# Down projection of a mixture of experts in split fp32r: high and low parts of the last 64 inner columns stacked on 128 partitions

## The chip, the cores and the metric

The kernel runs on one core of one Trainium2 chip. The metric is the device time of one execution in microseconds (us): the median of the runs shown. A profiled execution gives the trace that the rows below are from.

The engines are named as in the profile: PE is TensorE (PEld its weight loads), DVE is VectorE, ACT is ScalarE, POOL is GpSimd, SP issues most DMAs.

## The reference

An audio input of 128 sequences with 375 frames of 64 features is cut into 23 patches of 16 frames each, so there are 2944 tokens of 1024 values. They are normalised, projected to 512 values and normalised again; then come an attention layer and a feed-forward layer, both with a residual. Only the second is touched here. Each token goes through a shared expert, and through the two of eight experts that a router picks for it:

```python
scores = jax.nn.softmax((xf @ gate_w).astype(jnp.float32), axis=-1)
_, sel = jax.lax.top_k(scores + expert_bias[None, :], TOPK)
...
routed_in = xf[token_idx] * top_scores_sorted[:, None]
h = jax.nn.silu(jax.lax.ragged_dot(routed_in, w1, counts)) * jax.lax.ragged_dot(routed_in, w3, counts)
routed_out = jax.lax.ragged_dot(h, w2, counts)
out = jax.nn.silu(xf @ sw1) * (xf @ sw3) @ sw2
out = out.at[token_idx].add(routed_out)
```

The width is 512, the inner width (HID) 448, all in fp32.

## The kernel before

Four stages follow each other, each a block with its own buffers and a barrier at its end: `tokenise`, `attend`, `route_and_share` and `run_experts`. All engines have their own instruction streams, in the order of the code; semaphores join them. Most loops are written for a step that all engines take in turn, with the first steps and the last ones peeled off a hardware loop.

**Products in three parts.** A matrix product of two fp32 tensors is made of three matmuls in fp32r, a rounded format. Each operand is split into a high part (a copy that rounds, by ACT) and a low part (what the rounding left, a subtraction by DVE). High by high, low by high and high by low are added up in PSUM.

**The inner width** of 448 is cut into `MC` = 4 pieces, `HCS` = 128, 128, 128 and 64; `LAST` is 64. For the last piece, gate and up are one matmul group: the up half lies on PSUM partitions 0 to 63, the gate half on 64 to 127, and silu (`gate_of`) moves the latter down to partitions 0 to 63.

**The shared expert** runs in `route_and_share`, over 8 windows of 368 tokens, each with 3 token tiles of 128, 128 and 112. In a window `gate_and_up(v, m)` makes the four pieces of 128 or 64 inner columns (line 1438), ACT applies silu and DVE multiplies (`hidden`), ACT copies to `hid_hi`, DVE subtracts to `hid_lo`, and `down(v, j)` makes the tile's 512 outputs over the four pieces (line 1454): twelve matmuls, three a piece. In windows 0 to 3 the normalising, turning and gating of the next window's tiles is interleaved; `sxt`, the turned input, is loaded from HBM into one buffer there, issued by SP (line 1232) after the gate and up products of the window ahead (at step 4 of 6), and into two buffers for the later windows. The routing is worked out by DVE and POOL beside window 4 and later.

**The routed experts** run in `run_experts`, over 30 blocks of 256 slots. For a block, PE makes gate and up (84 matmuls, line 1880), then eight transposes of the next block's gathered rows (line 1890), and the down products of two halves of 128 slots: for each of the four pieces, three matmuls for either half (line 1902), 24 in all. In the same step ACT and DVE do silu, `hidden` and its parts for this block, and split the next blocks' weights, chunk by chunk: `weights(at, c)` of ACT copies 128 rows of `w13` and `HCS[c]` rows of `w2` to their high parts (lines 1815, 1822) and adds to `w_hi_done`; that of DVE waits for it and subtracts (lines 1928, 1929). Chunks 1 to 3 stand between the pieces of silu, chunk 0 of the block after at the step's end. `rows_high` and `rows_low` (lines 1826, 1943) split the turned rows; PE's next gate and up waits for the latter (`turned_lo`). The last piece's three down matmuls take 64 rows each:

```python
h, hl = hid_hi[0:HCS[c], c, tok], hid_lo[0:HCS[c], c, tok]
for q, (lhs, rhs) in enumerate(((h, w2_hi), (hl, w2_hi), (h, w2_lo))):
    mm = pe.matmul(y_ps[:, half, :], lhs, rhs[0:HCS[c], i, c, :], start=c == 0 and q == 0,
                   stop=c == MC - 1 and q == 2)
```

Of the kernel before, what the change touches and what calls it, by code (L numbers as in the profile page):

```python
# [8 lines left out]
F32 = mybir.dt.float32  # L9
F32R = mybir.dt.float32r  # L10
# [1060 lines left out]
def route_and_share(nc, gate_w, bias, sw1, sw2, sw3, ident, h_sb, normed_t, rows, table, slots, expert_of, out, h_stored):  # L1071

    with ExitStack() as ctx:
        def sb(name, shape, dt=F32):
            return ctx.enter_context(nc.sbuf_tensor(name, shape, dt))
# [55 lines left out]
        gated = sb("gated", [P, 2, WT])  # L1131
        hidden = sb("hidden", [P, 2, WT])
        hid_hi = sb("hid_hi", [P, MC, WT], F32R)
        hid_lo = sb("hid_lo", [P, MC, WT], F32R)

        ht_ps = ctx.enter_context(nc.psum_tensor("fht_ps", [P, KC, P], F32))
        gate_ps = ctx.enter_context(nc.psum_tensor("gate_ps", [P, DIM], F32))
# [198 lines left out]
        def _(act):  # L1336
# [35 lines left out]
            def step(u, i, v):  # L1372
                m = i - 1
                piece = v is not None and 0 <= m < MC
                if piece:
                    silu(v, m)
                if at := back(u, i, TURN):
                    high(at)
                if piece:
                    hidden_high(v, m)  # L1380
                if at := back(u, i, APPLY):
                    normalise(at)

                if known(u) and u == 0 and i >= TPU - 2:
                    if i == TPU - 2:
                        act.wait_ge(w_in, 16 * 5)
                    for c in ((0, 1), (2, 3))[i - (TPU - 2)]:
                        act.copy(w13_hi[:, c, :], raw[:, c, :]).then_inc(w_hi_done, 1)
                if known(u) and u == 1 and i < MC:
                    act.copy(w2_hi[0:HCS[i], i, :], raw2[0:HCS[i], i, :]).then_inc(w_hi_done, 1)  # L1390
            shared_steps(act, step)

# [8 lines left out]
        def _(pe):  # L1401
# [40 lines left out]
            def down(v, j):  # L1442
                R, tok = ROWS[j], slice(j * P, j * P + ROWS[j])
                if not (known(v) and v == 0 and j < 2):

                    pe.wait_ge(h_added, TPW * v + (j == 2))
                if known(v) and v == 0 and j == 0:
                    pe.wait_ge(w_lo_done, KC + MC)
                for c in range(MC):
                    if j == 0:  # L1450
                        pe.wait_ge(hid_lo_done, MC * v + c + 1)
                    h, hl = hid_hi[0:HCS[c], c, tok], hid_lo[0:HCS[c], c, tok]
                    for q, (lhs, rhs) in enumerate(((h, w2_hi), (hl, w2_hi), (h, w2_lo))):
                        mm = pe.matmul(y_ps[0:R, j % 2, :], lhs, rhs[0:HCS[c], c, :], start=c == 0 and q == 0,
                                       stop=c == MC - 1 and q == 2)
                mm.then_inc(y_done, 1)

            def step(u, i, v):
# [36 lines left out]
        def _(dve):  # L1495
# [9 lines left out]

            def hidden_low(v, m):
                dve.wait_ge(hid_hi_done, MC * v + m + 1)
                dve.tensor_tensor(hid_lo[0:HCS[m], m, :], hidden[0:HCS[m], m % 2, :],
                                  hid_hi[0:HCS[m], m, :].bitcast(F32), ALU.subtract).then_inc(hid_lo_done, 1)

            def add(v, j):
# [5 lines left out]
            def step(u, i, v):  # L1517
# [31 lines left out]
                if known(u) and u == 0 and i >= TPU - 2:  # L1549
                    for c in ((0, 1), (2, 3))[i - (TPU - 2)]:  # L1550
                        dve.wait_ge(w_hi_done, c + 1)
                        dve.tensor_tensor(w13_lo[:, c, :], raw[:, c, :], w13_hi[:, c, :].bitcast(F32), ALU.subtract)\
                            .then_inc(w_lo_done, 1)
                if known(u) and u == 1 and i < MC:
                    dve.wait_ge(w_hi_done, KC + i + 1)
                    dve.tensor_tensor(w2_lo[0:HCS[i], i, :], raw2[0:HCS[i], i, :], w2_hi[0:HCS[i], i, :].bitcast(F32),
                                      ALU.subtract).then_inc(w_lo_done, 1)
# [93 lines left out]
def run_experts(nc, w1, w2, w3, ident, rows, table, expert_of, out, h_stored):  # L1651

    with ExitStack() as ctx:
# [20 lines left out]
        gated = sb("egated", [P, 2, SLOTS])  # L1674
        hidden = sb("ehidden", [P, 2, SLOTS])
        hid_hi = sb("ehid_hi", [P, MC, SLOTS], F32R)
        hid_lo = sb("ehid_lo", [P, MC, SLOTS], F32R)
        y = sb("y", [P, HALVES, DIM])
        turnstile = sb("eturnstile", [P, 3])
        xt_ps = ctx.enter_context(nc.psum_tensor("ext_ps", [P, HALVES, KC, P], F32))  # L1680
# [124 lines left out]
        def _(act):  # L1805
            def step(after, front, rear):
                f, r = front and count(front), rear and count(rear)

                def weights(at, c):
# [9 lines left out]
                    if c == 1 and not is_first(at, 2):  # L1819

                        act.wait_ge(y_done, HALVES * (n - 1))
                    act.copy(w2_hi[0:HCS[c], i, c, :], raw2[0:HCS[c], c, :]).then_inc(w_hi_done, 1)  # L1822

                def rows_high(half):
# [39 lines left out]
        def _(pe):  # L1864
            def step(after, front, rear):
# [27 lines left out]
                def down(c):  # L1893
# [3 lines left out]
                    pe.wait_ge(hid_lo_done, MC * r + c + 1)  # L1897
                    for half in range(HALVES):
                        tok = slice(half * P, half * P + P)
                        h, hl = hid_hi[0:HCS[c], c, tok], hid_lo[0:HCS[c], c, tok]  # L1900
                        for q, (lhs, rhs) in enumerate(((h, w2_hi), (hl, w2_hi), (h, w2_lo))):
                            mm = pe.matmul(y_ps[:, half, :], lhs, rhs[0:HCS[c], i, c, :], start=c == 0 and q == 0,  # L1902
                                           stop=c == MC - 1 and q == 2)
                        if c == MC - 1:
                            mm.then_inc(y_done, 1)
                    if c < MC - 1:
                        mm.then_inc(down_done, 1)

# [10 lines left out]

        @block.vector  # L1920
        def _(dve):
            def step(after, front, rear):
                f, r = front and count(front), rear and count(rear)

# [25 lines left out]

                def hidden_low(m):
                    dve.wait_ge(hid_hi_done, MC * r + m + 1)
                    dve.tensor_tensor(hid_lo[0:HCS[m], m, :], hidden[0:HCS[m], m % 2, :],
                                      hid_hi[0:HCS[m], m, :].bitcast(F32), ALU.subtract).then_inc(hid_lo_done, 1)

                for m in range(MC):
# [64 lines left out]
```

## Time and profile before

| | |
|---|---|
| median of 3 runs | 2108.58 us (2108.11 to 2109.59) |
| the profiled execution's own time | 2108.55 us |
| its span, first to last instruction | 2106.9 us |
| mean granted clock of TensorE | 0.968 of full speed |
| PE busy | 1975.6 us, 94% of the span, 12289 matmuls |
| DVE busy | 1215.7 us, 58% |
| ACT busy | 965.2 us, 46% |
| POOL busy | 573.5 us, 27% |
| HBM traffic | 115 GB/s over the span |

The shares are means over four stages with different limits. The shared expert's down products are spread over 1366.0 to 1563.8 us of the span, and the routed experts fill the last quarter, from 1585.2 us (PE's first gate and up matmul there) on. The page's chain of work that ended last is nothing but PE in that quarter: 15% of the span on line 1880, 8% on line 1902, 1% on line 1890. A duration that the trace gives for a matmul overlaps the next one's; the distance between two starts is what one costs.

### The profile page before, as it was taken

To read this page: it belongs to the slowest core of one execution; us is meant where nothing else is said; L and a number is where in the kernel's file an instruction comes from. 1 tells how busy PE (TensorE), PEld (TensorE's weight loads), DVE (VectorE), ACT (ScalarE), POOL (GpSimd) and SP (SyncE) were. 2 spreads that over 40 slices of the span, in tenths; PEclk is the share of its full clock that TensorE was granted. 3 is DMA by queue.
4 is the path that set the end of the run, shared out by engine and by line. 5 is a ranking of instruction groups with operands and counts; after the bars stand their busy time and mean duration, and the time that the engine had idled before them with its cause. 6 is when DMAs were issued, how large, how long until landed. Compare 5 with 4: busy or idle time off the path is not lost. (4 is left out here: it accounts for less than half of the span.)

```text
span 2106.9 us, 37975 instructions
## 1 busy us (share of the span) xinstructions
PE 1975.6 (94%) x12289; PEld 1711.9 (81%) x12289; DVE 1215.7 (58%) x2549; ACT 965.2 (46%) x2078; POOL 573.5 (27%) x910
## 2 busy tenths in 40 slices
PE   5998599999999999999999996699969999999997
PEld 3776488888888888888888885688858888999996
DVE  4998355555555555555555553444426666666663
ACT  2544244444444444445444442432115666666663
POOL 2555111111111111011110111210453555555443
PEclk9999699999999999999999997799989999999999
DMA  4343512021121111111112110765467888888883
GB/s 116 124 144 103 166 47 71 35 70 37 67 70 35 70 43 62 70 35 70 49 55 70 35 41 22 211 192 168 101 142 227 229 227 228 219 222 222 225 224 75
DMA packets 145519, 243.19 MB, mean 115 GB/s; under 512 B 43073, under 2 KB 96513, under 8 KB 140353
## 3 DMA queue, kind: packets, MB, share of 16 engines
q1 hardware_dynamic: 125840, 197.86, 30.9%
q0 software_dynamic: 19632, 44.75, 9.7%
q8 instruction: 25, 0.41, 0.1%
q14 instruction: 22, 0.17, 0.0%
HBM read 189.49 MB, written 53.06 MB: 115 GB/s over the span
## 5 line engine op out<-in xcount | busy, mean ns | idle before, releaser
L610 POOL TENSOR_TENSOR rs<-var,aminus_half 128x4 f32<-128x4 f32 (+2 forms) x128 | 128.9, 1007 | 918.6 <-DVE var L916 918.6
L731 PE MATMUL proj_ps<-aw_hi,hn 128*128 (+2 forms) x768 | 248.7, 405 | 20.7 <-DVE aw_lo L899 17.3
L731 PE MATMUL proj_ps<-aw_hi,o_t 128*128 (+3 forms) x768 | 250.7, 408 | 2.3 <-DVE o_t L951 2.3
L1880 PE MATMUL egu_ps<-ext_hi,ew_hi 128*128 128x256 f32 x840 | 241.9, 288 | 3.1 <-DVE ext_lo L1943 3.1
L1880 PE MATMUL egu_ps<-ext_hi,ew_lo 128*128 128x256 f32 x840 | 238.2, 284 | 0.0
L1880 PE MATMUL egu_ps<-ext_lo,ew_hi 128*128 128x256 f32 x840 | 236.5, 282 | 0.0
L731 PE MATMUL kv_ps<-aw_hi,hn 128*92 (+1 forms) x1024 | 191.3, 285 | 4.2 <-DVE aw_lo L899 4.2
L731 PEld LDWEIGHTS proj_ps<-aw_hi,hn 128*128 128x128 f32 (+1 forms) x768 | 136.4, 186 | 48.0 <-issue 22.0
L1880 PEld LDWEIGHTS egu_ps<-ext_hi,ew_hi 128*128 128x128 f32 x840 | 158.3, 188 | 14.2 <-issue 10.7
L1928 DVE TENSOR_TENSOR ew_lo<-eraw,ew_hi 128x896 fp32r<-128x896 f32 x120 | 130.7, 1089 | 66.6 <-ACT ew_hi L1822 66.6
L633 ACT ACTIVATE e<-turn_ps,other_seq 92x92 f32<-92x92 f32 x512 | 128.4, 329 | 85.8 <-PE turn_ps L731 85.8
L731 PEld LDWEIGHTS proj_ps<-aw_hi,o_t 128*128 128x128 f32 (+1 forms) x768 | 134.8, 185 | 33.4 <-DVE o_t L951 2.6
L1880 PEld LDWEIGHTS egu_ps<-ext_lo,ew_hi 128*128 128x128 f32 x840 | 160.7, 191 | 0.0
L1880 PEld LDWEIGHTS egu_ps<-ext_hi,ew_lo 128*128 128x128 f32 x840 | 158.9, 189 | 0.0
L731 PE MATMUL proj_ps<-aw_lo,hn 128*128 (+3 forms) x384 | 152.4, 397 | 0.0
L731 PE MATMUL proj_ps<-aw_lo,o_t 128*128 (+2 forms) x384 | 152.0, 396 | 0.0
L731 PEld LDWEIGHTS kv_ps<-aw_hi,hn 128*92 128x92 f32 x1024 | 142.4, 160 | 6.0 <-DVE aw_lo L899 4.7
L731 PE MATMUL kv_ps<-aw_lo,hn 128*92 (+1 forms) x512 | 143.7, 281 | 0.0
L907 DVE TENSOR_TENSOR p_lo<-e,p_hi 92x368 fp32r<-92x368 f32 x128 | 68.6, 536 | 128.7 <-ACT p_hi L638 128.7
L683 ACT CAST q_t<-turn_ps 128x512 fp32r<-128x512 f32 (+1 forms) x96 | 54.6, 569 | 184.0 <-PE turn_ps L784 183.9
L971 DVE TENSOR_TENSOR h_sb<-proj_ps,h_sb 128x512 f32 (+3 forms) x96 | 66.1, 688 | 112.7 <-PE proj_ps L731 112.7
L1438 PE MATMUL gu_ps<-sxt,sw_hi 128*128 128x368 f32 x448 | 117.6, 337 | 5.3 <-DMA sxt<-normed_t 5.3
(219 smaller groups left out, 4911.5 us busy)
## 6 DMA issues: line engine op xcount, KB each, us to landing
hn<-normed_t SPq DMA_DIRECT2D x32, 1472.0 KB, 6.9
eraw<-in_L_ffn_w SPq DMA_DIRECT2D x120, 224.0 KB, 2.9
eraw<-in_L_ffn_w SPq DMA_DIRECT2D x120, 192.0 KB, 3.9
eraw<-in_L_ffn_w SPq DMA_DIRECT2D x90, 256.0 KB, 4.5
sxt<-normed_t SPq DMA_DIRECT2D x8, 1472.0 KB, 7.6
normed_t<-ht POOLq DMA_DIRECT2D x16, 512.0 KB, 4.0
normed_t<-fht SPq DMA_DIRECT2D x16, 512.0 KB, 3.8
xin<-in_x SPq DMA_DIRECT2D x16, 460.0 KB
```

What stands on the lines that cost most here:

```text
L610: pool.tensor_tensor(rs[0:R, s, :], var[0:R, s, :], minus_half[0:R, :], ALU.pow)\
L633: one = act.activation(*queries, ACT.Exp, bias=other_seq[:, j:j + 1], scale=float(HD) ** -0.5)
L683: act.copy(q_t[:, 0, :, j * P:j * P + R], turn_ps[:, s % 2, 0:REP * R].rearrange("p (h t) -> p h t", h=REP))\
L731: mm = pe.matmul(out, lhs, rhs, start=start and n == 0, stop=stop and n == len(pairs) - 1)
L907: dve.tensor_tensor(p_lo[:, g % 2, :], e[:, g % 2, :], p_hi[:, g % 2, :].bitcast(F32), ALU.subtract)\
L971: dve.tensor_tensor(tile, proj_ps[0:R, (j + 1) % 2, :], tile, ALU.add).then_inc(h_added, 1)
L1438: mm = pe.matmul(gu_ps[:, m % 2, k, 0:WT], lhs, rhs, start=c == 0 and q == 0, stop=c == KC - 1 and q == 2)
L1880: mm = pe.matmul(gu_ps[:, m, k, :], lhs, rhs[:, i, c, :], start=c == 0 and q == 0, stop=c == KC - 1 and q == 2)
L1928: dve.tensor_tensor(w13_lo[:, i, c], raw[:, c], w13_hi[:, i, c].bitcast(F32), ALU.subtract)
```

## The change

For the last 64 inner columns, the high and the low part of `hidden` no longer lie in two tensors but on top of each other: the high part on partitions 0 to 63 of `hid_hi`, the low part on partitions 64 to 127 of the same columns. The high weights of these 64 rows are written twice, on either half, and the low weights have zeros on the upper half. One matmul over 128 rows then makes high by high and low by high, and a second one high by low, where there were three over 64 rows. This is done in the shared expert and in the routed ones. `hid_lo` has three pieces instead of four. Added are one ACT copy of 64x512 per block (and one in the shared expert), and a DVE memset in either stage.

```diff
-        hid_lo = sb("hid_lo", [P, MC, WT], F32R)
+        hid_lo = sb("hid_lo", [P, MC - 1, WT], F32R)
...
                 if known(u) and u == 1 and i < MC:
+                    if i == MC - 1:
+                        act.copy(w2_hi[LAST:P, i, :], raw2[0:LAST, i, :])
                     act.copy(w2_hi[0:HCS[i], i, :], raw2[0:HCS[i], i, :]).then_inc(w_hi_done, 1)
...
-                    h, hl = hid_hi[0:HCS[c], c, tok], hid_lo[0:HCS[c], c, tok]
+                    if c == MC - 1:
+                        pe.matmul(y_ps[0:R, j % 2, :], hid_hi[:, c, tok], w2_hi[:, c, :], start=False, stop=False)
+                        mm = pe.matmul(y_ps[0:R, j % 2, :], hid_hi[:, c, tok], w2_lo[:, c, :], start=False, stop=True)
+                        continue
+                    h, hl = hid_hi[:, c, tok], hid_lo[:, c, tok]
...
+                low = hid_hi[LAST:P, m, :] if m == MC - 1 else hid_lo[:, m, :]
+                dve.tensor_tensor(low, hidden[0:HCS[m], m % 2, :],
                                   hid_hi[0:HCS[m], m, :].bitcast(F32), ALU.subtract).then_inc(hid_lo_done, 1)
...
+                    if i == MC - 1:
+                        dve.memset(w2_lo[LAST:P, i, :].bitcast(F32), 0.0)
                     dve.wait_ge(w_hi_done, KC + i + 1)
...
-        hid_lo = sb("ehid_lo", [P, MC, SLOTS], F32R)
+        hid_lo = sb("ehid_lo", [P, MC - 1, SLOTS], F32R)
...
+                    if c == MC - 1:
+                        act.copy(w2_hi[LAST:P, i, c, :], raw2[0:LAST, c, :])
                     act.copy(w2_hi[0:HCS[c], i, c, :], raw2[0:HCS[c], c, :]).then_inc(w_hi_done, 1)
...
+                        if c == MC - 1:
+                            pe.matmul(y_ps[:, half, :], hid_hi[:, c, tok], w2_hi[:, i, c, :], start=False, stop=False)
+                            pe.matmul(y_ps[:, half, :], hid_hi[:, c, tok], w2_lo[:, i, c, :], start=False, stop=True)                                .then_inc(y_done, 1)
+                            continue
+                        h, hl = hid_hi[:, c, tok], hid_lo[:, c, tok]
...
+            dve.memset(w2_lo[LAST:P, :, MC - 1, :].bitcast(F32), 0.0)
...
+                    low = hid_hi[LAST:P, m, :] if m == MC - 1 else hid_lo[:, m, :]
+                    dve.tensor_tensor(low, hidden[0:HCS[m], m % 2, :],
                                       hid_hi[0:HCS[m], m, :].bitcast(F32), ALU.subtract).then_inc(hid_lo_done, 1)
```

On PE, a routed block's down products end like this before, with the last full piece's last matmul first and the next block's gate and up behind (`ey_ps` are the down results, `egu_ps` those of gate and up; shapes are those of the result):

```order
L1902 MATMUL ey_ps<-ew_lo,ehid_hi 128x512
L1902 MATMUL ey_ps<-ew_hi,ehid_hi 128x512
L1902 MATMUL ey_ps<-ew_hi,ehid_lo 128x512
L1902 MATMUL ey_ps<-ew_lo,ehid_hi 128x512
L1902 MATMUL ey_ps<-ew_hi,ehid_hi 128x512
L1902 MATMUL ey_ps<-ew_hi,ehid_lo 128x512
L1902 MATMUL ey_ps<-ew_lo,ehid_hi 128x512
L1880 MATMUL egu_ps<-ext_hi,ew_hi 128x256
L1880 MATMUL egu_ps<-ext_hi,ew_lo 128x256
```

The same place in the changed kernel, whose lines are numbered a little higher:

```order
L1916 MATMUL ey_ps<-ew_lo,ehid_hi 128x512
L1911 MATMUL ey_ps<-ew_hi,ehid_hi 128x512
L1912 MATMUL ey_ps<-ew_lo,ehid_hi 128x512
L1911 MATMUL ey_ps<-ew_hi,ehid_hi 128x512
L1912 MATMUL ey_ps<-ew_lo,ehid_hi 128x512
L1890 MATMUL egu_ps<-ext_hi,ew_hi 128x256
L1890 MATMUL egu_ps<-ext_hi,ew_lo 128x256
```

The six matmuls of the last piece have become four, and nothing else has changed its place on PE.

On ACT, the same step between the third silu and the split of the next block's rows stands so before (`egated` is silu's result, `ew_hi` the high weights, `ehid_hi` the high part of hidden, `ext_hi` that of the turned rows):

```order
L1832 ACTIVATE egated<-egu_ps 128x256
L1815 CAST ew_hi<-eraw 128x896
L1822 CAST ew_hi<-eraw 64x512
L1838 CAST ehid_hi<-ehidden 128x256
L1832 ACTIVATE egated<-egu_ps 64x256
L1838 CAST ehid_hi<-ehidden 64x256
L1826 CAST ext_hi<-ext_ps 128x4x128 x2
```

And so in the changed kernel:

```order
L1842 ACTIVATE egated<-egu_ps 128x256
L1823 CAST ew_hi<-eraw 128x896
L1831 CAST ew_hi<-eraw 64x512
L1832 CAST ew_hi<-eraw 64x512
L1848 CAST ehid_hi<-ehidden 128x256
L1842 ACTIVATE egated<-egu_ps 64x256
L1848 CAST ehid_hi<-ehidden 64x256
L1836 CAST ext_hi<-ext_ps 128x4x128 x2
```

One more cast of 64x512 stands ahead of the one that adds to `w_hi_done`; what follows moves back by it.

## Rows read from the trace of the kernel before

**Rows 1.** Chain of waits in one block: start us, us, what

```profile
1621.49 10.27 PE egu_ps L1880 x84
```

**Rows 2.** Windows view, one block: stretch, length, busy PE PEld DVE ACT POOL, clock, DMA, GB/s

```profile
1621.50:1638.45 16.95, 16.95 (x117) 15.29 (x117) 11.60 (x21) 10.60 (x20) 7.82 (x9) 1.00 0.83 227
```

**Rows 3.** Order of time, PE, down matmuls: start us, us, engine, line, operation

```profile
1904.89 0.40 PE L1902 MATMUL ey_ps<-ew_lo,ehid_hi 128*128 128x512 f32 x1
1905.13 0.40 PE L1902 MATMUL ey_ps<-ew_hi,ehid_hi 128*128 128x512 f32 x1
```

**Rows 4.** Order of time, PE, from one block into the next

```profile
1907.71 0.39 PE L1902 MATMUL ey_ps<-ew_lo,ehid_hi 128*128 128x512 f32 x1
1908.03 0.49 PE L1902 MATMUL ey_ps<-ew_hi,ehid_hi 64*128 64x512 f32 x1
1908.37 0.39 PE L1902 MATMUL ey_ps<-ew_hi,ehid_lo 64*128 64x512 f32 x1
...
1909.30 0.39 PE L1902 MATMUL ey_ps<-ew_lo,ehid_hi 64*128 64x512 f32 x1
1909.62 0.39 PE L1880 MATMUL egu_ps<-ext_hi,ew_hi 128*128 128x256 f32 x1
1909.85 0.28 PE L1880 MATMUL egu_ps<-ext_hi,ew_lo 128*128 128x256 f32 x1
```

**Rows 5.** Order of time, PEld and PE, shared expert, window 5

```profile
1509.03 0.18 PEld L1454 LDWEIGHTS y_ps<-sw_hi,hid_hi 64*128 64x128 f32 x1 [0.56 <-DVE hid_lo L1508]
...
1511.89 0.40 PE L1454 MATMUL y_ps<-sw_lo,hid_hi 128*128 128x512 f32 x1
...
1513.11 0.49 PE L1454 MATMUL y_ps<-sw_hi,hid_hi 128*112 128x512 f32 x1
1513.44 0.39 PE L1454 MATMUL y_ps<-sw_hi,hid_lo 128*112 128x512 f32 x1
```

**Rows 6.** Order of time, ACT, in the same block as rows 3

```profile
1896.20 0.93 ACT L1815 CAST ew_hi<-eraw 128x896 fp32r<-128x896 f32 x1
1897.04 0.62 ACT L1822 CAST ew_hi<-eraw 128x512 fp32r<-128x512 f32 x1
1897.55 0.41 ACT L1838 CAST ehid_hi<-ehidden 128x256 fp32r<-128x256 f32 x1
...
1901.61 0.38 ACT L1832 ACTIVATE egated<-egu_ps 128x256 f32<-128x256 f32 x1 [0.84 <-PE egu_ps L1880]
...
1902.72 0.62 ACT L1822 CAST ew_hi<-eraw 64x512 fp32r<-64x512 f32 x1
...
1904.11 0.38 ACT L1832 ACTIVATE egated<-egu_ps 64x256 f32<-64x256 f32 x1
```

**Rows 7.** Order of time, DVE, in the same block

```profile
1903.56 1.08 DVE L1928 TENSOR_TENSOR ew_lo<-eraw,ew_hi 128x896 fp32r<-128x896 f32 x1
...
1906.99 1.29 DVE L1943 TENSOR_TENSOR ext_lo<-ext_ps,ext_hi 128x512 fp32r<-128x512 f32 x2 [0.19 <-ACT ext_hi L1826]
```

**Rows 8.** sxt in windows 1 to 3: issues, first uses; issues' median us to landing

```profile
1368.00 0.71 SPq L1232 DMA_DIRECT2D sxt<-normed_t  x1
...
1378.04 0.41 PE L1438 MATMUL gu_ps<-sxt,sw_hi 128*128 128x368 f32 x1
...
1400.56 0.57 SPq L1232 DMA_DIRECT2D sxt<-normed_t  x1
...
1409.31 0.42 PE L1438 MATMUL gu_ps<-sxt,sw_hi 128*128 128x368 f32 x1
...
1431.53 0.43 SPq L1232 DMA_DIRECT2D sxt<-normed_t  x1
...
1440.55 0.41 PE L1438 MATMUL gu_ps<-sxt,sw_hi 128*128 128x368 f32 x1
...
sxt<-normed_t SPq DMA_DIRECT2D x1, 1472.0 KB, 8.7
...
sxt<-normed_t SPq DMA_DIRECT2D x1, 1472.0 KB, 8.2
```

More of the change, by code:

```diff
@@ L1451, in down @@
                         pe.wait_ge(hid_lo_done, MC * v + c + 1)
-                    h, hl = hid_hi[0:HCS[c], c, tok], hid_lo[0:HCS[c], c, tok]
+                    if c == MC - 1:
[3 more added lines that the diff above has]
+                    h, hl = hid_hi[:, c, tok], hid_lo[:, c, tok]
                     for q, (lhs, rhs) in enumerate(((h, w2_hi), (hl, w2_hi), (h, w2_lo))):
-                        mm = pe.matmul(y_ps[0:R, j % 2, :], lhs, rhs[0:HCS[c], c, :], start=c == 0 and q == 0,
-                                       stop=c == MC - 1 and q == 2)
+                        mm = pe.matmul(y_ps[0:R, j % 2, :], lhs, rhs[:, c, :], start=c == 0 and q == 0, stop=False)
                 mm.then_inc(y_done, 1)
@@ L1507, in hidden_low @@
                 dve.wait_ge(hid_hi_done, MC * v + m + 1)
-                dve.tensor_tensor(hid_lo[0:HCS[m], m, :], hidden[0:HCS[m], m % 2, :],
+                low = hid_hi[LAST:P, m, :] if m == MC - 1 else hid_lo[:, m, :]
+                dve.tensor_tensor(low, hidden[0:HCS[m], m % 2, :],
                                   hid_hi[0:HCS[m], m, :].bitcast(F32), ALU.subtract).then_inc(hid_lo_done, 1)
@@ L1899, in down @@
                         tok = slice(half * P, half * P + P)
-                        h, hl = hid_hi[0:HCS[c], c, tok], hid_lo[0:HCS[c], c, tok]
+                        if c == MC - 1:
[3 more added lines that the diff above has]
+                        h, hl = hid_hi[:, c, tok], hid_lo[:, c, tok]
                         for q, (lhs, rhs) in enumerate(((h, w2_hi), (hl, w2_hi), (h, w2_lo))):
[L1902 to L1905, printed above, removed]
+                            mm = pe.matmul(y_ps[:, half, :], lhs, rhs[:, i, c, :], start=c == 0 and q == 0, stop=False)
                     if c < MC - 1:
@@ L1952, in hidden_low @@
                     dve.wait_ge(hid_hi_done, MC * r + m + 1)
-                    dve.tensor_tensor(hid_lo[0:HCS[m], m, :], hidden[0:HCS[m], m % 2, :],
+                    low = hid_hi[LAST:P, m, :] if m == MC - 1 else hid_lo[:, m, :]
+                    dve.tensor_tensor(low, hidden[0:HCS[m], m % 2, :],
                                       hid_hi[0:HCS[m], m, :].bitcast(F32), ALU.subtract).then_inc(hid_lo_done, 1)
```

## The prediction

> **What bounds the kernel now.** I read the chain of waits first, then the busy time by stretch, then the order of time of the one engine that they name. In the expert stage the chain never leaves TensorE: per block of 256 slots it is 84 gate and up matmuls in 10.27 us, eight transposes and 24 down matmuls, over and over [rows 1]. The windows view of one such block says the same: in 16.95 us PE is busy for 16.95, VectorE for 11.60, ScalarE for 10.60, the clock granted to TensorE is 1.00 and the 16 DMA engines are busy 0.83 of the time [rows 2]. So a block ends when PE has no more to stream, and what PE no longer does there comes off the time, until another engine or the weights' loads end later. A busy PE need not be an efficient one, so the starts of its matmuls are read next: the distance from one start to the next is the price of a matmul, not its duration (neighbours overlap).
>
> Such starts show two things. A down matmul over 128 rows and 512 columns comes 0.24 us after the one ahead, and that pair lies on either side of a wait on hid_lo that was already satisfied: a wait that has nothing to wait for costs nothing [rows 3]. In the last 64 inner columns the pitch within the group is the same, (1909.30 - 1908.37) / 4 = 0.23 us: half the rows save no time. But at its borders PE loses time. The first 64-row matmul comes 0.32 us after the last full one, the second 0.34 after that; the first gate and up matmul of the next block comes 0.32 after the last 64-row one, the second 0.23 after that [rows 4], where 10.27 / 84 = 0.12 is usual [rows 1]. There the weight load of the next matmul isn't pulled ahead of the running one. The shared expert has the same borders, in every token tile: 0.33 us, for instance, from the first matmul after the 64-row group to the second [rows 5].
>
> **What comes off in the expert stage.** From the last full down matmul (1907.71) to the second gate and up matmul of the next block (1909.85) it is 2.14 us now [rows 4]. With two matmuls over 128 rows for each half, all of one shape, the same stretch is five pitches of 0.233 and one of 0.12, 1.29 us. That is 0.85 us a block: 0.47 for the two matmuls left out and 0.38 for two borders. There are 30 blocks; 29 are followed by another: 24.7 us. In the last block the first half's result ends the path (it is copied out while the second half is computed); there 0.32 + 0.34 + 0.23 becomes 0.23 + 0.23, so 0.4 us more.
>
> The border on the way in has no wait between its two matmuls, so it can only be the shape. The one on the way out has a wait as well, on the next block's inputs. I put it down to the shape too, since a satisfied wait is free in rows 3. The Trainium skill (TensorEngine Tiling (Array Packing), Key Properties) says that a change of the tiling mode drains TensorE, which would make both borders a matter of shape; these rows bear it out at the border without a wait, 0.32 us for 0.23. By that rule the sum is the one here; without it the way out keeps its price, the second rival below.
>
> **What is added on the path.** Per block ScalarE makes one more copy of 64x512, the upper half of w2_hi, ahead of the one it makes now. DVE's subtractions for the last weight chunk wait for it, and behind them on DVE stand the last pieces of hidden, and the split of the next block's rows (ext_lo), for which PE's next gate and up matmul waits. ScalarE's start there hangs on PE itself (its third silu waited 0.84 us for PE [rows 6]), so this chain begins anew in every block and can't pile up. A cast of 128x512 holds ScalarE for 0.51 us before the next starts (1897.04 to 1897.55), one of 64x512 lasts 0.62 like it. The second copy then starts at 1902.72 + 0.51 and ends at 1903.85 [rows 6]. DVE, which starts that subtraction at 1903.56 now, starts it 0.33 later with some 0.04 of handing over (an estimate), and ext_lo ends not at 1906.99 + 1.29 = 1908.28 but at 1908.61 [rows 7]. PE meanwhile wants its first gate and up matmul at 1907.71 + 5 x 0.233 = 1908.88, and the load of its weights a pitch earlier, at 1908.64. So the chain that had 1.3 us to spare has 0 to 0.25 left. I take nothing for it, by the nearest row, the same copy unshifted. The low end is nothing as well (PE can't start before it is done with its own work). The other end is a copy as long as the 128x896 one in rows 6, whose successor starts 0.84 us after it: 0.33 more, so 0.1 to 0.35 late, 3 to 10 us over 29 blocks. The high part on partitions 64 to 127 comes from partitions 0 to 63; that a move across partitions is no dearer is seen in silu, which takes its last piece from partitions 64 to 127 in 0.38 us, as long as a full one [rows 6].
>
> In the prologue, before the first block, the same copy stands in the chain that follows the loaded weights, with no PE work over it: 0.5 us, once. The zero rows cost one DVE memset of 64x1024 while the first weights are still under way, and one of 64x512 in the shared expert, beside ScalarE's extra copy there: I take nothing, and at most the 1.3 us of a pair of 128x512 subtractions in rows 7. The low part of the last piece only changes its place. SP's and POOL's queues are as they were; a block of 16.1 us moves the same bytes at a DMA share of 0.83 x 16.95 / 16.1 = 0.87, which is no bound. The expert stage: 24.7 + 0.4 - 0.5 = 24.6 us.
>
> **What comes off in the shared expert.** A tile's stretch from the last full matmul (1511.89) to the second one of the next tile (1513.44) is 1.55 us [rows 5] and becomes four pitches of 0.233, 0.93: 0.62 us. There are 8 windows of 3 tiles, 24 x 0.62 = 14.9. Not all of it arrives:
> - In windows 4 to 7, nothing covers the first tile's wait for the last hid_lo (0.56 us at 1509.03, [rows 5]), so the border on the way in is inside a wait there, and about 0.2 of the 0.62 stays, 0.8 in all. The last tile has no successor: 0.2.
> - Windows 1 to 3 read one buffer of sxt, whose load is issued when the window before has finished its gate and up products, and flies while PE does the three down tiles. PE uses it 0.55 us after it landed in window 2 (issued 1400.56, 8.2 us under way, first used 1409.31), 1.34 in window 1 (8.7 us) and 0.82 in window 3 (8.2 us) [rows 8]. Down tiles that take 3 x 0.62 = 1.86 less bring PE there before the data: of 5.6 us 2.6 arrive, and 3.0 go into three new waits on this DMA. The ends are 0 (the load speeds up) and 5.6 (it slows down by what is left).
>
> The shared expert: 14.9 - 0.8 - 0.2 - 3.0 = 10.9 us, taken as 10.8 for the extra copy and memset in its second step. Together 24.6 + 10.8 = 35.4 us. The profiled execution took 2108.55 us (span 2106.9, and 1.65 around it), practically the median of 2108.58; so 2108.55 - 35.4 = 2073.2 us.
>
> **The rivals.**
> - *The ScalarE and DVE chain ends after PE.* It has 0 to 0.25 us left by the sum above. For it speaks how near that is; against it that ScalarE's copy is known to a few hundredths. A copy 0.33 us slower, late by some 0.25 a block, gives 29 x 0.25 = 7 us back: 2080.4.
> - *The border on the way out belongs to its wait, not to the shape.* Then (0.32 + 0.23) - (0.23 + 0.12) = 0.2 us stays in 29 blocks, and about as much in some 18 tiles of the shared expert that don't end at a load: 5.8 + 3.6 = 9.4 us, 2082.6. Against it stands the free wait of rows 3.
> - *The sxt loads don't bind:* 3.0 us more come off, 2070.2. For it would speak that the stores beside them move too; against it that all of that traffic is the same.
> - *Slower than before:* the copy into partitions 64 to 127 is paid several times over. At four times its length, 2.5 us, DVE starts 2.2 us late, PE waits 2.0 us in each of 29 blocks, and 58 - 35 = 23 us are lost: 2131. It decides against the change from 35.4 / 29 = 1.2 us of waiting, a copy of about 1.9 us. The 0.38 us of silu across the halves speaks against it.
> - *The change doesn't do what it says:* the listing has two matmuls for three in each of the groups; there is no chance left to it.
>
> **How the numbers follow.** The forecast has 0.66, the late chain 0.14, the border that stays 0.07, free loads 0.08, the slower case 0.03, and 0.02 are for a gain that is swallowed by something that I don't see. The bounds of the unknown costs, -3 for the loads and +10 for the chain, span most of this: 2069.5 to 2084 holds eight in ten and a little more. This kernel's measurement can tell about 0.2% (4.2 us) from no change: faster by more than that 0.95, within it 0.02, slower 0.03.
>
> **What would show it.** Right: per block in the chain, gate and up still 10.27 less 0.1, the down part near 5.1 us; a period of 16.1 us; no start distance above 0.24 within or after the down matmuls; PE waiting for sxt in windows 1 to 3, for 0.5 to 1.3 us each. The chain theory would show PE waiting for ext_lo in each block; the border theory a distance of 0.32 at the first gate and up matmul with no wait behind it; the slower case a 64x512 cast well above 0.62 us. Wrong altogether: a granted clock below 1.00 in the expert stage, or 128-row matmuls in the last group that stand more than 0.24 apart.

## The result and the profile after

| | before | after |
|---|---|---|
| median of four runs | 2109.09 us | 2088.94 us (2087.39 to 2090.21) |
| ratio | | 0.9902, 95% interval 0.9889 to 0.9914 |
| span of the profiled execution | 2106.9 us | 2085.3 us |
| PE busy, matmuls | 1975.6 us, 12289 | 1945.8 us, 12205 |

The kernel is faster by 1%, 20 us. The forecast was 2073.2 us, with a range that ended at 2084.0: the direction was right, and 13.8 us of the 35.4 are missing from the span. Five points on the way, read off the order of time in both traces, say where:

| stretch | before | after | saved | forecast |
|---|---|---|---|---|
| up to PE's first gate and up of window 0 | 1345.11 | 1344.51 | 0.6 | 0 |
| from there to the start of PE's last shared down matmul | 218.66 | 210.07 | 8.6 | 10.8 |
| from there to POOL's first instruction of the expert stage | 1.90 | 5.93 | -4.0 | 0 |
| from there to PE's first gate and up of the experts | 19.52 | 20.71 | -1.2 | -0.5 |
| from there to the end | 521.7 | 504.1 | 17.6 | 25.1 |
| sum | | | 21.6 | 35.4 |

The first line is not the change's: in the ten runs of this document whose code is the same up to that point, these two among them, it lies anywhere between 1342.1 and 1346.6.

**The expert blocks.** Two successive blocks of the changed kernel in the windows view (columns as in [rows 2]), and pieces of its chain of waits:

```profile
1770.41:1786.78 16.37, 16.31 (x116) 14.96 (x115) 11.65 (x21) 10.98 (x22) 8.01 (x9) 1.00 0.89 236
1786.78:1803.20 16.42, 16.42 (x117) 15.12 (x116) 11.80 (x21) 11.13 (x22) 7.83 (x9) 1.00 0.87 232
```

```profile
1779.98 10.34 PE egu_ps L1890 x84
1791.19 4.22 PE ey_ps L1916 x18
1796.35 10.29 PE egu_ps L1890 x84
```

A block takes about 16.4 us where 16.95 stood and 16.1 was forecast. The clock is 1.00 and the DMA share 0.87 to 0.89, as forecast. The down part is as forecast too: from 1791.19 to 1796.35 it is 5.16 us, for "near 5.1". Gate and up is not: 10.3 us, no less than in [rows 1]. Where one passes into the other, the order of time answers to [rows 4]:

```profile
1795.25 0.39 PE L1911 MATMUL ey_ps<-ew_hi,ehid_hi 128*128 128x512 f32 x1
...
1795.96 0.39 PE L1912 MATMUL ey_ps<-ew_lo,ehid_hi 128*128 128x512 f32 x1
1796.30 0.38 PE L1890 MATMUL egu_ps<-ext_hi,ew_hi 128*128 128x256 f32 x1
1796.52 0.28 PE L1890 MATMUL egu_ps<-ext_hi,ew_lo 128*128 128x256 f32 x1
```

Inside the last group the pitch is (1795.96 - 1795.25) / 3 = 0.24. But the first gate and up matmul still comes 0.34 later, and the second 0.22 after that: as wide as the border of before, though all shapes are alike now. ScalarE and DVE in the same block suggest why (they answer to [rows 6, 7]):

```profile
1788.92 0.39 ACT L1842 ACTIVATE egated<-egu_ps 128x256 f32<-128x256 f32 x1 [0.84 <-PE egu_ps L1890]
1789.20 0.94 ACT L1823 CAST ew_hi<-eraw 128x896 fp32r<-128x896 f32 x1
1790.16 0.62 ACT L1831 CAST ew_hi<-eraw 64x512 fp32r<-64x512 f32 x1
1790.79 0.62 ACT L1832 CAST ew_hi<-eraw 64x512 fp32r<-64x512 f32 x1
1791.32 0.40 ACT L1848 CAST ehid_hi<-ehidden 128x256 fp32r<-128x256 f32 x1
```

```profile
1791.44 1.09 DVE L1941 TENSOR_TENSOR ew_lo<-eraw,ew_hi 128x896 fp32r<-128x896 f32 x1 [0.48 <-ACT ew_hi L1832]
...
1794.88 1.29 DVE L1956 TENSOR_TENSOR ext_lo<-ext_ps,ext_hi 128x512 fp32r<-128x512 f32 x2 [0.19 <-ACT ext_hi L1836]
```

The new copy lasts 0.62 us like its neighbours. But it starts 0.96 after the cast ahead of it, where 0.83 was usual (1901.89 to 1902.72 in the trace before, the first line below), and its successor starts 0.63 after it, not 0.51. So it does not overlap the instructions on either side of it, and costs 0.13 + 0.63 = 0.76 us instead of 0.51. DVE's subtraction starts 2.52 us after the third silu, where it was 1.95 (1901.61 to 1903.56, [rows 6, 7]): 0.57 later, not 0.33. ext_lo ends at 1794.88 + 1.29 = 1796.17, and PE would have wanted its first gate and up matmul at 1795.96 + 0.23 = 1796.19, with its weights loaded a pitch before. The profile itself names ext_lo as the releaser at three of the 29 borders only and "issue" at the other 26, as it does in the kernel before; that the chain is the cause is shown by the late copy below. From the trace before:

```profile
1901.89 0.93 ACT L1815 CAST ew_hi<-eraw 128x896 fp32r<-128x896 f32 x1
...
1903.68 0.41 ACT L1838 CAST ehid_hi<-ehidden 128x256 fp32r<-128x256 f32 x1 [0.35 <-DVE ehidden L1948]
```

**The end of the shared stage.** POOL's last instruction there scatters the last rows of the routing table; the next one belongs to the expert stage. Before:

```profile
1553.36 0.93 POOL L1329 DMA_INDIRECT table<-payload,slots  x1 [0.30 <-issue]
1565.67 0.10 POOL L1744 MEMSET eturnstile<- 128x3 f32 x1 [11.39 <-POOLq L1073]
```

After:

```profile
1552.01 0.93 POOL L1329 DMA_INDIRECT table<-payload,slots  x1 [0.30 <-issue]
1560.51 0.10 POOL L1752 MEMSET eturnstile<- 128x3 f32 x1 [7.58 <-POOLq L1073]
```

Between the scatter and the barrier lie 7.6 us now, 11.4 before. PE's last matmul of the stage starts 9.2 us earlier than before (1563.77 to 1554.58), the scatters end only 1.4 us earlier, and the next stage begins 5.2 us earlier. The 48 scatters begin only 2.9 us earlier (1493.43 to 1490.50), and from the first to the last it is 61.5 us where it was 59.9; what PE saves meanwhile doesn't move them. That reads as if the landing of the scatters, not PE, ended the stage now.

**The windows.** PE in the changed kernel, at three places:

```profile
1365.34 1.03 PE L1423 MATMUL gate_ps<-gate_parts,fht 128*128 128x16 f32 x8 [0.90 <-DVE logits L1529]
...
1407.44 0.44 PE L1440 MATMUL gu_ps<-sxt,sw_hi 128*128 128x368 f32 x1 [1.29 <-DMA sxt<-normed_t]
...
1439.46 0.44 PE L1440 MATMUL gu_ps<-sxt,sw_hi 128*128 128x368 f32 x1 [0.81 <-DMA sxt<-normed_t]
```

The waits for sxt are there, in windows 2 and 3, not in window 1. There PE waited 0.90 for the logits instead, which DVE makes behind the new memset (0.48 us at 1363.93). It is the memset and not ScalarE's extra copy: the wait is 0.90 as well in the run below that has the memset there but no copy, and gone in the one that sets the zeros at the stage's start. And behind the first wait for sxt TensorE's clock fell (windows view):

```profile
1406.00:1408.00 2.00, 0.71 (x5) 0.62 (x5) 1.66 (x6) 0.85 (x2) 0.23 (x2) 1.00 1.03 353
1408.00:1410.00 2.00, 2.00 (x11) 2.00 (x10) 0.00 (x0) 0.00 (x0) 0.79 (x3) 0.70 1.10 327
1410.00:1412.00 2.00, 2.00 (x8) 2.00 (x7) 0.00 (x0) 0.00 (x0) 0.00 (x0) 0.50 0.56 143
1412.00:1414.00 2.00, 2.00 (x16) 1.97 (x16) 0.08 (x1) 0.59 (x2) 0.00 (x0) 0.95 0.00 0
```

PE was busy for 0.71 of the 2 us with the wait; then the granted clock was 0.70, 0.50 (that is 1.2 of 2.4 GHz) and 0.95, which is 2 x (0.30 + 0.50 + 0.05) = 1.7 us of full speed.

### The profile page after: what moved, and what is told of

It is laid out like the page before. It is cut to its first block and busy times, and to the rows that moved or that the text cites. A ratio compares the mean times of both kernels' runs of the same rounds, so it can differ in the third digit from the quotient of the medians.

```text
span 2085.3 us, 37840 instructions
## 1 busy us (share of the span) xinstructions
PE 1945.8 (93%) x12205; PEld 1704.5 (82%) x12205; DVE 1220.4 (59%) x2551; ACT 979.1 (47%) x2109; POOL 553.0 (27%) x910
## 5 line engine op out<-in xcount | busy, mean ns | idle before, releaser
L731 PE MATMUL proj_ps<-aw_hi,hn 128*128 (+2 forms) x768 | 248.8, 405 | 20.2 <-DVE aw_lo L899 16.9
```

The source lines that it names most:

```text
L731: mm = pe.matmul(out, lhs, rhs, start=start and n == 0, stop=stop and n == len(pairs) - 1)
```

## The experiments

All ratios below are to the kernel before on the same chip. The changed kernel stands at 0.9902, and 0.0010 is 2.1 us. The interval of each ratio reaches 0.0009 to 0.0016 to either side, so a difference of two ratios is known to some 0.002, 4 us; what is smaller is read from distances within the traces, between the points of the table above.

**The second copy, made later.** Theory: the chain over ScalarE and DVE is late because the copy stands in it. The copy moves behind the last silu and reads the half that is already rounded:

```diff
-                    if c == MC - 1:
-                        act.copy(w2_hi[LAST:P, i, c, :], raw2[0:LAST, c, :])
...
+                    if front and m == MC - 1:
+                        act.wait_ge(w_hi_done, 2 * KC * (f + 1))
+                        act.copy(w2_hi[LAST:P, front[1], m, :], w2_hi[0:LAST, front[1], m, :].bitcast(F32))
                     if rear:
                         hidden_high(m)
```

> The changed kernel, but in the expert stage ScalarE writes the upper half of w2_hi later, from the lower half that it has just written, between the last silu and the last copy of hidden, where it waited 1.7 us for DVE; the copy that DVE's subtraction waits for is alone again. Theory (the chain ScalarE, DVE, ext_lo ends after PE in each block): the block's period falls from 16.38 to 16.1 us, no distance above 0.24 us in front of the first gate and up matmul, 29 x 0.27 = 7 to 8 us off, near 2081. Rival (the way out of the down products costs PE a border whatever stands ahead): the period stays at 16.38 and the time at 2089.

Measured: 2079.1 us, 0.9857 (0.9842 to 0.9872), 9.5 us better than the changed kernel. From PE's first gate and up of the experts to the end it is 496.8 us, 24.9 less than before, where 25.1 was forecast. Its block in the windows view, and PE at the border:

```profile
1888.23:1904.34 16.11, 16.11 (x116) 15.10 (x114) 11.64 (x21) 11.04 (x22) 7.54 (x9) 1.00 0.88 237
```

```profile
1903.87 0.40 PE L1912 MATMUL ey_ps<-ew_hi,ehid_hi 128*128 128x512 f32 x1
1904.11 0.39 PE L1913 MATMUL ey_ps<-ew_lo,ehid_hi 128*128 128x512 f32 x1
1904.34 0.28 PE L1891 MATMUL egu_ps<-ext_hi,ew_hi 128*128 128x256 f32 x1
1904.46 0.28 PE L1891 MATMUL egu_ps<-ext_hi,ew_lo 128*128 128x256 f32 x1
```

16.11 us a block and pitches of 0.23 and 0.12 at the border: the forecast's block, with the same matmuls, the same bytes and the same number of copies. Only the copy's place in the chain was wrong.

**The same copy onto partitions 0 to 63.** Is it the copy as such, or the partitions that it writes? It goes to a spare buffer; the upper half of w2_hi is zero, so the low part of hidden times the high weights is left out for the last 64 columns.

```diff
-                        act.copy(w2_hi[LAST:P, i, c, :], raw2[0:LAST, c, :])
+                        act.copy(twin[0:LAST, :], raw2[0:LAST, c, :])
...
+            dve.memset(w2_hi[LAST:P, :, MC - 1, :].bitcast(F32), 0.0)
```

> The changed kernel, but ScalarE's extra copy of 64x512 in the expert stage writes partitions 0 to 63 of a spare buffer instead of partitions 64 to 127 of w2_hi, whose upper half holds zeros (so the low part by the high weights is left out for the last 64 columns). Theory (a copy that starts on other partitions than its neighbours isn't overlapped with them, 0.13 us before and 0.12 after): the two casts stand 0.51 us apart as in the kernel before, the chain is 0.25 us shorter, the period 16.1 to 16.2 us, 5 to 7 us off, near 2083. Rival (the mere second copy makes the chain late, or reading across partitions does): within 1.5 us of the changed kernel, 2089.

Measured: 2081.65 us, 0.9864 (0.9849 to 0.9879), 8 us better. ScalarE:

```profile
1788.83 0.93 ACT L1824 CAST ew_hi<-eraw 128x896 fp32r<-128x896 f32 x1
1789.66 0.61 ACT L1832 CAST etwin<-eraw 64x512 fp32r<-64x512 f32 x1
1790.18 0.62 ACT L1833 CAST ew_hi<-eraw 64x512 fp32r<-64x512 f32 x1
1790.70 0.40 ACT L1849 CAST ehid_hi<-ehidden 128x256 fp32r<-128x256 f32 x1
```

0.83 and 0.52: this copy overlaps both neighbours. Here the blocks alternate: from one block's first gate and up matmul to the next one's it is 16.19 us (as from 1876.69 to 1892.88) or 16.11. So even at the pitch that the forecast took, the chain is 0 to 0.08 late and not 0 to 0.25 early; in the mean that is 0.04 of the 0.27 us by which a block of the changed kernel (16.38) exceeds 16.11, and the longer pitch is the rest.

**Read and written on partitions 64 to 127.** Is it the crossing from one half to the other, or that the output changes its half? The 64 rows are loaded twice, so that the copy need not cross:

```diff
+                        if c == MC - 1:
+                            sp.dma_start(raw2[LAST:P, c, :], w2[bass.ds(e, 1), c * P:c * P + LAST, :]
+                                         .rearrange("a p n -> (a p) n")).then_inc(w_in[c], 16)
...
-                        act.copy(w2_hi[LAST:P, i, c, :], raw2[0:LAST, c, :])
+                        act.copy(w2_hi[LAST:P, i, c, :], raw2[LAST:P, c, :])
```

> The changed kernel, but in the routed experts the last 64 rows of w2 are loaded twice, onto either half of the raw buffer, so ScalarE's second copy reads partitions 64 to 127 and writes partitions 64 to 127. It tells apart what holds that copy. If a change of the output's partitions from one instruction to the next does: the copy still starts 0.96 us after the 128x896 one and its successor 0.63 after it, the period stays at 16.38, 2089 us. If the crossing from partitions 0 to 63 to partitions 64 to 127 does: 0.83 and 0.51, period 16.19 as with the copy on the lower half, 2081.7 us. The extra load is 128 KB a block at a DMA share of 0.87; if it binds, the time is above 2089 and PE waits for the weights.

Measured: 2085.53 us, 0.9898 (0.9883 to 0.9913), as the changed kernel.

```profile
1787.38 0.94 ACT L1826 CAST ew_hi<-eraw 128x896 fp32r<-128x896 f32 x1
1788.35 0.62 ACT L1834 CAST ew_hi<-eraw 64x512 fp32r<-64x512 f32 x1
1788.97 0.62 ACT L1835 CAST ew_hi<-eraw 64x512 fp32r<-64x512 f32 x1
1789.50 0.40 ACT L1851 CAST ehid_hi<-ehidden 128x256 fp32r<-128x256 f32 x1
```

0.97 and 0.62 again, without a crossing, and a mean period of 16.38. So the crossing isn't what costs; a change of the half from one instruction to the next does, of the output in the changed kernel (where all three casts read from partition 0 on), of both input and output here.

**The change in the experts alone.** The kernel before with the edits of `run_experts`.

> The change in the expert stage alone; the shared expert is as before. Theory (the two stages add up; 17.6 us between the first gate and up matmul and the end, less 1.2 in the prologue): 16 us below the kernel before, near 2092.5, the end of the shared expert as before. Rival (one of the two explains all that came off): 2089 or 2109.

Measured: 2092.74 us, 0.992 (0.9907 to 0.9934), as expected. By the ratios the shared expert's half of the change brings 0.0018, 3.8 us, of the 10.8 forecast, a difference no larger than its uncertainty; by the points of the table it is 8.6 - 4.0 = 4.6 us.

**Fewer scatters, after and before.** Does POOL hold the end of the shared stage? The last four tiles' scatters are left out (part of the table's slots stay empty), in the changed kernel and, as a control, in the kernel before.

```diff
-            for n in range(TILES):
+            for n in range(TILES - 4):
```

> The changed kernel, but the slots of the last four token tiles aren't scattered into the table (8 of 48 indirect DMAs left out, 10 us of POOL's 62). Theory (POOL's scatters, which end at 1552.9 plus landing, hold the barrier behind the shared expert since PE is done with it at 1555): the stage's end comes 1.5 us after PE's last matmul instead of 5.5, 4 us off, near 2085. Rival (the barrier waits for the last output store, or for something else): no change, 2089.

> A control: the kernel before without the last four tiles' eight scatters of the routing table (part of its slots stay empty, so some routed tokens are lost). Theory (in the kernel before PE ends the stage, POOL's scatters have slack there): no change, 2109.5 us, within 0.1%. Rival (the scatters cost time wherever they stand, by their traffic or by the blocks of the next stage that they change): about 5 us faster, 2104, as in the changed kernel.

Measured: 2083.5 us, 0.9877 (0.9861 to 0.9892) in the changed kernel, 5.3 us better; 2106.92 us, 0.9999 (0.999 to 1.0008) in the kernel before. POOL in the first:

```profile
1541.41 0.96 POOL L1329 DMA_INDIRECT table<-payload,slots  x1 [0.30 <-issue]
1556.51 0.10 POOL L1752 MEMSET eturnstile<- 128x3 f32 x1 [14.14 <-POOLq L1073]
```

The same scatters cost nothing where PE ends the stage after them, and hold it where PE is done first; without them the stage ends 4.0 us earlier (1560.51 to 1556.51), 1.9 us after the start of PE's last matmul as in the kernel before. In every run of this document the stage ends either 1.9 us after the start of that matmul or 7.2 to 7.6 us after the end of the last scatter, which leaves no place for a third cause such as the output stores.

**Half of sxt.** Do the loads hold PE in windows 2 and 3? For windows 1 to 3 only the high half is loaded.

```diff
+                if not known(v) or 0 < v < SHARED:
+                    sp.dma_start(xt[:, slot, 0].bitcast(F32),
+                                 normed_t[bass.ds(v, 1), :, 0].rearrange("a p c t -> (a p) c t")).then_inc(xt_in[slot], 16)
+                    return
```

> The changed kernel, but SP's load of sxt for windows 1 to 3 moves the high half only (the low half keeps window 0's values, so the low by high part of gate and up is wrong in these windows). Theory (PE overtakes the load of sxt): the waits of 1.29 us in window 2 and 0.81 in window 3 go, and with the first of them the stretch of lower granted clock behind it, some 1.6 us: 3.7 us in all, 2085.2 us. It lies ahead of POOL's scatters, which move with it, so it should reach the end. Rival (these waits cover something else that is late there, ScalarE or VectorE): 2089, with PE waiting as long for the other engine; a rival in between: the waits go and the clock falls all the same, 2086.8.

Measured: 2081.73 us, 0.9883 (0.9868 to 0.9898), 4.0 us better; from PE's first gate and up of window 0 to its last shared down matmul it is 206.42 us for 210.07, 3.65 less, of 3.7 expected. No wait for sxt is left in these windows, and the clock stays:

```profile
1406.00:1408.00 2.00, 2.00 (x14) 2.00 (x13) 0.60 (x4) 0.00 (x0) 1.02 (x4) 1.00 0.50 150
1408.00:1410.00 2.00, 2.00 (x19) 1.97 (x17) 0.33 (x1) 0.84 (x2) 0.00 (x0) 1.00 0.81 227
```

**Zero rows alone.** What are the borders worth without any matmul left out? In the kernel before, all matmuls of the last piece run over 128 rows, with zeros in the upper halves.

```diff
-                    h, hl = hid_hi[0:HCS[c], c, tok], hid_lo[0:HCS[c], c, tok]
+                    h, hl = hid_hi[:, c, tok], hid_lo[:, c, tok]
...
+            for t in (w2_hi, w2_lo):
+                dve.memset(t[LAST:P, :, MC - 1, :].bitcast(F32), 0.0)
```

> The kernel before, three matmuls in the last piece as there, but all of them over 128 rows: the upper halves of hid_hi, hid_lo, w2_hi and w2_lo hold zeros, set once at the start of either stage. No matmul is left out and ScalarE gets no copy, so the borders of shape alone are taken away. Theory (a border of 64 and 128 rows costs PE some 0.1 us at each of four starts, on the way in and on the way out): 0.38 us in each of 29 blocks, 11 us, and some 3.5 in the shared expert, where part goes into waits for sxt and for POOL: 2094.5 us (2092 to 2097), period 16.57. Rival (the way out belongs to its wait): 0.19 a block, 5.5 us, and 2 in the shared expert: 2102, period 16.76. Rival (rows matter, not borders): no change, 2109.5, or slower.

Measured: 2089.26 us, 0.9913 (0.9899 to 0.9926): by this alone almost as fast as the changed kernel. Its chain, and PE at the border:

```profile
1740.18 5.62 PE ey_ps L1904 x24
1745.80 10.07 PE egu_ps L1882 x84
1756.75 5.62 PE ey_ps L1904 x24
```

```profile
1894.28 0.40 PE L1904 MATMUL ey_ps<-ew_hi,ehid_lo 128*128 128x512 f32 x1
1894.51 0.39 PE L1904 MATMUL ey_ps<-ew_lo,ehid_hi 128*128 128x512 f32 x1
1894.74 0.28 PE L1882 MATMUL egu_ps<-ext_hi,ew_hi 128*128 128x256 f32 x1
1894.86 0.28 PE L1882 MATMUL egu_ps<-ext_hi,ew_lo 128*128 128x256 f32 x1
```

The period is 1756.75 - 1740.18 = 16.57, so the borders are 0.38 a block, the way out among them: its wait is still there, and costs nothing. The whole is some 4 us better than expected. In the shared expert more arrived than the 3.5 us that I had taken: 5.9 us, from 1343.96 to PE's last matmul at 1556.70 (212.74 for 218.66). In the experts it was 12.8 us from PE's first gate and up to the end (521.7 to 508.9), where 11 was taken; the first block alone gained 1.1 (19.28 to 18.18).

**All three at once.** The late copy, fewer scatters and half of sxt, in the changed kernel.

> The changed kernel with three edits together: the second copy of the high weights made later on ScalarE, eight scatters fewer (slots of the table left empty) and sxt loaded by its high half alone in windows 1 to 3 (low by high wrong there). If the missing time has these three causes and they are independent, the gains add up: 2089 - 9.8 - 5.4 - 3.7 = 2070 us (2068 to 2072), close to or a little below the time that the prediction's sum gave without them. If one of them only covered another, 2074 or more.

Measured: 2070.24 us, 0.982 (0.9807 to 0.9834), 17.3 us better than the changed kernel, of 9.5 + 5.3 + 4.0 = 18.8 singly. In the trace, PE's last shared down matmul comes 3.4 us sooner after window 0's start than in the changed kernel, the stage's end 4.0 sooner after that, and the experts take 0.5 less up to PE's first gate and up and 8.6 less behind it. The causes are different ones and add up, within what the ratios can tell.

**Versions that compute everything.** First, both halves are loaded, in either stage, and one cast over 128 partitions takes the place of the two:

```diff
-                    if c == MC - 1:
-                        act.copy(w2_hi[LAST:P, i, c, :], raw2[0:LAST, c, :])
-                    act.copy(w2_hi[0:HCS[c], i, c, :], raw2[0:HCS[c], c, :]).then_inc(w_hi_done, 1)
+                    act.copy(w2_hi[:, i, c, :], raw2[:, c, :]).then_inc(w_hi_done, 1)
```

> The changed kernel without ScalarE's second copy in either stage: the last 64 rows of the down weights are loaded twice, onto either half of the raw buffer, and one cast over 128 partitions makes both. Theory: the chain over ScalarE and VectorE is as short as in the kernel before, period 16.11, the prologue 0.7 us shorter than in the changed kernel: 2078.5 us (2077 to 2080), a little below the late copy. Rival: the second load takes as much from the other loads as the copy took from ScalarE: 2084 or more.

Measured: 2078.98 us, 0.9864 (0.9849 to 0.9879): the chain's pieces are 10.08 and 4.22 and the period 16.11 again. Then the loads of sxt are also issued ahead of the stores of their step, and DVE sets the zeros of the shared expert at the stage's start:

```diff
+                if not (known(u) and u in (0, SHARED)) and i == MC:
+                    sp.wait_ge(gu_done, MC * u)
...
+                    load(u)
                 if at := back(u, i, APPLY):
                     store_rows(at)
...
+            dve.memset(w2_lo[LAST:P, MC - 1, :].bitcast(F32), 0.0)
             dve.wait_ge(gate_hi_done, 1)
...
-                    if i == MC - 1:
-                        dve.memset(w2_lo[LAST:P, i, :].bitcast(F32), 0.0)
```

> A version that computes everything: as the run that loads the last 64 rows of the down weights twice, and in the shared expert SP's load of sxt stands ahead of the stores of its step, and VectorE sets the zero rows at the stage's start. Theory: the waits for sxt in windows 2 and 3 (1.29 and 0.81 us), the lower clock behind the first (1.6 us) and the wait of 0.90 for the logits in window 1 go or shrink; of these 4.6 us 3 to 4 arrive: 2075 us (2073 to 2077). Rival: the load lands no earlier when it is issued earlier, since it hangs on the same traffic: 2078.

Measured: 2074.41 us, 0.9845 (0.9832 to 0.9858), 4.0 us better than the one before it by the ratios; no wait for sxt is left behind window 0, and the wait of 0.90 for the logits, which stands in the run before it, is gone too. Up to PE's last shared down matmul it is 205.58 us for 210.55 there. POOL still ends the stage, 5.6 us behind that matmul, but its scatters end earlier as well (1548.88 for 1554.02), so this gain arrives. POOL there:

```profile
1547.95 0.93 POOL L1330 DMA_INDIRECT table<-payload,slots  x1 [0.30 <-issue]
1556.18 0.10 POOL L1753 MEMSET eturnstile<- 128x3 f32 x1 [7.30 <-POOLq L1073]
```

It beats both kernels, by 1.5% and 0.6%.

## Why the prediction missed

Of the 13.8 us that are missing, 7.5 are lost in the blocks of the experts, 4.0 at the end of the shared stage, 2.2 in its windows and 0.7 ahead of the first block; 0.6 came back by chance, from the start of window 0.

- **0.85 us a block: right.** The late copy shows 16.95 - 16.11 = 0.84, and the zero rows split it: 0.38 for the borders, the rest for the two matmuls. The rival that gave the way out to its wait fell with the same runs. The rule of the Trainium skill that the prediction cited (TensorEngine Tiling (Array Packing), Key Properties: a change of the tiling mode drains TensorE) agrees with the zero rows: with one shape throughout, the distance at the way out is 0.23.
- **"I take nothing for it, by the nearest row, the same copy unshifted": the step that failed first.** The pitch of 0.51 came from a cast whose neighbours wrote from the same partition on. The silu that was called as evidence showed a duration (0.38 us), not what it does to the starts around it. The trace of before had a hint: that silu starts 0.43 us after a cast of 0.41 (1903.68 to 1904.11), behind its end, where a silu over all partitions of 0.38 us and the cast behind it start 0.28 apart (1901.61 to 1901.89). The copy costs 0.76 us in the chain. This is the rival "The ScalarE and DVE chain ends after PE", priced at 7 us and given 0.14: the stage lost 7.5, nearly all by that price. The remaining slack was too large as well: with the copy at 0.51 it was not 0 to 0.25 us but 0 to -0.08. In the prologue 1.2 us were lost for 0.5; the late copy gave back 0.6 (1559.30 to 1579.42, 20.12 for 20.71), and what is beyond that can't be told from the spread of this stretch (last section). The slack of 0 to 0.25 us should have been read as an even chance.
- **"SP's and POOL's queues are as they were": the second step that failed.** That is so, but they have their own end. The sum over the shared stage asked what of the 14.9 us arrives at PE's last matmul, but not what else ends the stage. POOL's 48 scatters end 1.4 us earlier, PE 9.2: 4.0 us are lost, shown by leaving scatters out on both sides. The trace of before had it: its scatters end at 1553.36 + 0.93 = 1554.29; with the 7.6 us that follow them in the changed kernel the stage could have ended at 1561.9, 3.8 us before it did (1565.67). PE gained 9.2 - 1.4 = 7.8 on the scatters, and 7.8 - 3.8 = 4.0 is what was lost.
- **"3.0 go into three new waits on this DMA": near, but not all.** Two waits came, of 1.29 and 0.81 us. What the sum lacked is the 0.90 for the logits in window 1, and the lower clock behind the first wait, 1.7. The memset and the copy in that step had been priced at 0.1. Together the windows gave 8.6 for 10.8. (By its own rows the sum should have had 2.7 that arrive and 2.9 in waits, for 2.6 and 3.0; and the copy at which the change stops paying comes out at about 1.75 us, not 1.9. Neither mattered.)
- **In the experts, the clock (1.00), the DMA share (0.87 to 0.89 for 0.87) and the down part (5.16 us for 5.1):** as forecast.

## What to carry to other kernels

Where a gain takes the slack from another chain, price that chain by the distance between starts, under the same conditions (same partitions before and after), and count a slack of some tenths as none. For each stage that is shortened, find what else ends it, and by how much it is behind. If a mixed shape is the loss, pad with zeros first: here that alone brought nearly all that the stacking brought as first made (0.9913 for 0.9902); with the copy out of the chain the stacking takes another 16.57 - 16.11 = 0.46 us off each block.

## What the runs showed that I had not expected

- On ScalarE two casts of 128x896 and 64x512 overlap by some 0.1 us when both write from partition 0 on. If the second writes from partition 64 on, it starts only after the first has ended, and so does the one after it: 0.96 and 0.63 for 0.83 and 0.52. The Trainium skill (VectorE: DVE Perf Modes, Two Vector instructions with no wait between them) says as a model that a VectorE instruction is held until the earlier ones have finished when an input of it starts in another quadrant (32 partitions) than the first input of the last instruction that read the same memory, or its output in another than the last output written there. These rows show the like on ScalarE.
- TensorE's granted clock fell to 0.50 behind PE's wait for sxt in window 2 in four runs: after 1.29 us in the changed kernel, 1.30 with the late copy, 1.27 with fewer scatters and 1.92 with the copy onto partitions 0 to 63. In the two that load the weights twice but keep the order of the sxt load, PE waited 1.60 and 1.80 us there and the clock stayed at 1.00. What decides it, these runs don't show, so the fall is a risk of such a wait and no fixed price.
- From POOL's first instruction of the expert stage to PE's first gate and up, runs of the same code differ: 19.5 us in the kernel before and 20.3 in it with fewer scatters, whose expert stage is the same. With the stacked kernel's copy where the change puts it, it is 20.3 to 21.0 in four runs, 20.5 with the copy onto partitions 0 to 63, in the four whose copy is late or gone 20.1 to 20.2, and 22.3 in the one that loads the rows twice and still makes the copy. So the copy's price there, some 0.6 us, is no larger than the spread, and what made the one run of 22.3 is open.
